# A decoder layer: weights converted in turn 0, and self-attention's sums over keys with the probabilities stationary

### What is the reference?

```python
x = x + self_attn(_layernorm(x), Wqkv_w, Wqkv_b)           # 16 heads of 32, rotary, causal
x = x + cross_attn(_layernorm(x), ctx_512, ctx_512)        # 32 query heads and 8 key heads of 16
x = x + ffn(_layernorm(x), gate_up_packed, gate_up_scales, down_packed, down_scales)

# self_attn, after qkv and the rotation of q and k
scores = jnp.einsum('bthd,bshd->bhts', q, k * scale) + causal_mask
attn = jax.nn.softmax(scores, axis=-1)
out = jnp.einsum('bhts,bshd->bthd', attn, v)               # the sums over keys

# ffn: 4-bit weights with a scale per 128 inputs, hidden width 1408, silu(gate) * up,
#      down projection, y / rms(y)
```

### Which lines change?

The sums over keys take, for each head, the 128x128 transposed probabilities as the stationary operand and stream that head's 32 columns of values and one column of ones. Their result has queries on partitions, with the denominator in column 32. The copies `o_t` and `den_t` and the transposes behind them are gone. The weight stage's work is done in turn 0, its barrier is gone, the three weight transfers are started by ScalarE, and the row of ones in `k_stack` is written by ScalarE. Unpacking moves to turns 0 to 3, 15 and 16, stands as one block at the start of VectorE's turn, and its scaling of the down rows goes to ScalarE. The statistics of the third layernorm are taken in an earlier turn, and the order of the pieces within a turn is different on every engine. The mask matmuls are as before.

```diff
-        BATCH_TURNS = (0, 1, 2, NB - 1, NB, NB + 1)
+        BATCH_TURNS = (0, 1, 2, 3, NB - 1, NB)
...
-        v = sb("v", [P, NH, HD], F32, tmp)
+        v = sb("v", [P, NH, HD + 1], F32, tmp)
...
# pe_turn
+            def self_sums(r, bank):
+                for i in range(8):
+                    h = 8 * r + i
+                    last = nc.tensor.matmul(bank[:, (HD + 1) * i:(HD + 1) * (i + 1)], prob[:, h // 4, h % 4, :], v[:, h, :],
+                                            start=True, stop=True)
+                last.then_inc(a2_pe.sem, 1)
...
             if exists(a):
-                pe.wait_ge(*a2_act.after(a, "e3"))
+                pe.wait_ge(*a2_act.after(a, "e1"))
                 pe.wait_ge(*last_user((a1_dve, a + 1, "bk"), (a2_dve, a - 1, "att")))
-                for j in range(4):
-                    for i in range(4):
-                        last = nc.tensor.matmul(q1[HD * i:HD * (i + 1), j * P:(j + 1) * P], v[:, 4 * j + i, :],
-                                                prob[:, j, i, :], start=True, stop=True, tile_position=(0, HD * i))
-                last.then_inc(a2_pe.sem, 1)
+                self_sums(0, q1)
+            if exists(c):
+                pe.wait_ge(*a3_dve.after(c, "m2"))
+                cross_scores(3)
+            if exists(a):
                 pe.wait_ge(*a2_act.after(a, "e3"))
                 pe.wait_ge(*(unpacked(t, "down") if batch(t) is not None else a2_act.after(a, "max")))
-                for j in range(4):
-                    for i in range(4):
-                        last = nc.tensor.matmul(t0[HD * i:HD * (i + 1), 0:P], ones_a[:, j, :],
-                                                prob[:, j, i, :], start=(j == 0), stop=(j == 3), tile_position=(0, HD * i))
-                last.then_inc(a2_pe.sem, 1)
-            if exists(c):
-                pe.wait_ge(*a3_dve.after(c, "m2"))
-                cross_scores(3)
-            if exists(a):
-                pe.wait_ge(*a2_act.after(a, "o"))
-                for j in range(4):
-                    last = nc.tensor.transpose(q1[:, j * P:(j + 1) * P], o_t[:, j, :], ident)
-                last.then_inc(a2_pe.sem, 1)
...
-                pe.wait_ge(*a2_act.after(a, "den"))
-                nc.tensor.transpose(t0[:, 0:P], den_t[:], ident).then_inc(a2_pe.sem, 1)
+                self_sums(1, t0)
...
# dve_turn
+            if batch(t) is not None:
+                dve.wait_ge(*i_words(batch(t)))
+                ...
+                codes(dve, batch(t), magnitude, sign, u_dve)
+            if first(t):
+                dve.wait_ge(loaded["x_first"], 16)
+                dve_stats(dve, 0, ln_dve, st1, mv1, var1)
+                dve_scale(dve, 0, ln_dve, ln_pool, z1[:], mv1, rstd1)
+                dve_weights(dve, 0)
...
-                dve.wait_ge(*a2_pe.after(a, "db"))
-                den = t0[:, 0:P].rearrange("p (i r) -> p i r", i=4)[:, :, 0:4].rearrange("p i j -> p j i")
-                nc.vector.reciprocal(inv1[:], den).then_inc(a2_dve.sem, 1)
-                dve.wait_ge(*a2_pe.after(a, "ob"))
+                dve.wait_ge(*a2_pe.after(a, "pv0"))
+                dve.wait_ge(*a2_pe.after(a, "pv1"))
                 dve.wait_ge(*a2_pool.after(a - 1, "x"))
+                halves = [bank[:, 0:8 * (HD + 1)].rearrange("p (h d) -> p h d", h=8) for bank in (q1, t0)]
+                for r in (1, 0):
+                    last = nc.vector.reciprocal(inv1[:, 8 * r:8 * (r + 1)], halves[r][:, :, HD])
+                last.then_inc(a2_dve.sem, 1)
                 dve.wait_ge(*a2_dve.after(a, "inv"))
-                nc.vector.tensor_tensor(att1[:], q1[:].rearrange("p (j i d) -> p j i d", j=4, i=4),
-                                        bc(inv1[:], 3, HD), ALU.mult).then_inc(a2_dve.sem, 1)
+                for r in (1, 0):
+                    nc.vector.tensor_tensor(att1[:, 8 * r:8 * (r + 1), :], halves[r][:, :, 0:HD],
+                                            bc(inv1[:, 8 * r:8 * (r + 1)], 2, HD), ALU.mult).then_inc(a2_dve.sem, 1)
...
# act_turn
-                nc.scalar.copy(o_t[:].rearrange("p j q -> p (j q)"), q1[:]).then_inc(a2_act.sem, 1)
...
-                nc.scalar.copy(den_t[:], t0[:, 0:P]).then_inc(a2_act.sem, 1)
...
# the weights, in turn 0 (act_weights and dve_weights likewise; called at three places of the turn)
+        def pe_weights(pe, part):
+            pe.wait_ge(loaded[("wq", "wk", "wv")[part]], 16)
+            for u in range(KD * part, KD * (part + 1)):
+                if u >= 4:
+                    pe.wait_ge(*w_dve.after(0, f"w{u - 4}"))
+                for t in range(KD):
+                    last = nc.tensor.transpose(banks[4 + u % 4][:, t * P:(t + 1) * P],
+                                               raw_w[:, KD * part + t, u % KD * P:(u % KD + 1) * P], ident)
+                last.then_inc(w_pe.sem, 1)
...
# program of VectorE, program of ScalarE
-                nc.vector.memset(k_stack[3 * HD:3 * HD + 1, :, :], 1.0).then_inc(pads_zeroed, 1)
+                for part, name in enumerate(("wq", "wk", "wv")):
+                    act.dma_start(raw_w[:, KD * part:KD * (part + 1), :],
+                                  wqkv[part * D:(part + 1) * D, :].rearrange("(t p) e -> p t e", p=P)).then_inc(loaded[name], 16)
+                act.wait_ge(loaded["consts"], CONSTS)
+                nc.scalar.activation(k_stack[3 * HD:3 * HD + 1, :, :], bc(ident[3 * HD:3 * HD + 1, :], 1, NH),
+                                     ACT.Copy, bias=1.0, scale=0.0).then_inc(pads_zeroed, 1)
```

More of the change, by code:

```diff
@@ L97, with __init__ @@
     AHEAD = 3
-    def __init__(self, sem, names, ahead=AHEAD, unit=1):
+    def __init__(self, sem, names, ahead=AHEAD, unit=1, first=0):
         self.sem = sem
@@ L103, in __init__ @@
         self.unit = unit
+        self.first = first
         assert len(set(self.names)) == len(self.names)
@@ L109, in after @@
     def after(self, b, name):
-        count = (b + self.ahead) * len(self.names) + self.names.index(name) + 1
+        count = (b - self.first + self.ahead) * len(self.names) + self.names.index(name) + 1
         return self.sem, count * self.unit
@@ L185, in tiles_of, with first_tile, i_words, codes @@
             return min(2, IT - 2 * i)
+        def first_tile(i):
+            return 2 * i
+        def i_words(i):
+            return loaded[f"words{i % 2}"], i // 2 * WORDS + tiles_of(i) * WORDS // 2
+        def codes(dve, i, magnitude, sign, steps):
+            n = tiles_of(i)
+            half_words = words[:, 2 * (i % 2):2 * (i % 2) + n].bitcast(U16)
+            planes = code[:, 0:n].rearrange("p w n k l -> p (w n) k l")
+            for k in range(4):
+                if k:
+                    dve.wait_ge(*steps.after(i, f"code{k - 1}"))
+                left = 9 - 4 * k
+                shift = ALU.logical_shift_left if left >= 0 else ALU.logical_shift_right
+                nc.vector.tensor_scalar(magnitude[:, 0:n], half_words, abs(left), 0x0E00, shift, ALU.bitwise_and).then_inc(steps.sem, 1)
+                nc.vector.tensor_scalar(sign[:, 0:n], half_words, 12 - 4 * k, 0x8000, ALU.logical_shift_left, ALU.bitwise_and).then_inc(steps.sem, 1)
+                dve.wait_ge(*steps.after(i, f"sign{k}"))
+                nc.vector.tensor_tensor(planes[:, :, k, :], magnitude[:, 0:n].rearrange("p w (n l) -> p (w n) l", l=P // 4),
+                                        sign[:, 0:n].rearrange("p w (n l) -> p (w n) l", l=P // 4), ALU.bitwise_or).then_inc(steps.sem, 1)
@@ L187, in load_words, with down_rows @@
+        def down_rows(rows, w, tile):
+            for n in range(KD):
+                last = nc.scalar.activation(rows[:, w, n, :].rearrange("p (l k) -> p k l", k=4), code[:, w, 2 * KD + n].bitcast(F16),
+                                            ACT.Copy, scale=s_dn[:, tile, n:n + 1])
+            return last
         def load_words(sp, i):
             for w in range(tiles_of(i)):
-                sp.dma_start(words[:, w, 0:2 * D // 8].rearrange("p (w c) -> p w c", w=2), gu_tiles[2 * i + w]).then_inc(loaded["words"], 16)
@@ L190, in load_words @@
[L190 to L251, removed]
@@ L322, in decoder_layer @@
         a4_pool = Steps(sem("a4_pool"), "v x")
-        u_dve = Steps(sem("unpack_dve"), "magnitude0 sign0 code0 magnitude1 sign1 code1 magnitude2 sign2 code2 magnitude3 sign3 code3 rows0 rows1")
-        u_pe = Steps(sem("unpack_pe"), "gu0 down0 gu1 down1")
-        u_act = Steps(sem("unpack_act"), "gu0 down0 gu1 down1")
+        u_dve = Steps(sem("unpack_dve"), "magnitude0 sign0 code0 magnitude1 sign1 code1 magnitude2 sign2 code2 magnitude3 sign3 code3")
+        u0_pe = Steps(sem("unpack0_pe"), "down gu")
+        u1_pe = Steps(sem("unpack1_pe"), "down gu")
+        u0_act = Steps(sem("unpack0_act"), "rows down gu")
+        u1_act = Steps(sem("unpack1_act"), "rows down gu")
+        u_pe, u_act = (u0_pe, u1_pe), (u0_act, u1_act)
         shift_row = Steps(sem("shift_row"), "self", unit=16)
@@ L344, in unpacked @@
         def unpacked(t, part):
```

(184 more changed lines are left out.)

247 lines of the change are left out of this document (114 added, 133 removed).

### Where does the old version spend its time?

The page is one execution under the profiler, slowest core; times in us unless marked ns, Lnnn a source line. Parts: engine busy times, 40 slices in busy tenths (PEclk is TensorE's granted clock), DMA queues, the critical chain, the costliest instruction groups (busy, mean ns, idle before and its releaser), DMA issues. The chain is left out here.

```text
span 809.7 us, 16403 instructions
## 1 busy us (share of the span) xinstructions
PE 721.3 (89%) x5774; PEld 411.8 (51%) x5774; DVE 576.7 (71%) x977; ACT 438.0 (54%) x695; POOL 368.8 (46%) x389
## 2 busy tenths in 40 slices
PE   4587999999999999999896564988999989999997
PEld 3255555555655555555463331323555545555575
DVE  4698977788877878777888863766865776655631
ACT  3144666666566666566564623676445654554441
POOL 0224334443434444344432311799655656566551
PEclk9799999999999999999997766999999999999999
DMA  8600000000000000000000000000000000000111
GB/s 279 211 9 3 12 2 2 1 0 1 1 0 1 0 1 1 0 1 1 2 11 5 4 1 0 2 0 1 0 1 1 1 0 18 36 0 1 40 57 61
DMA packets 17336, 15.53 MB, mean 19 GB/s; under 512 B 10751, under 2 KB 11018, under 8 KB 17294
## 3 DMA queue, kind: packets, MB, share of 16 engines
q1 hardware_dynamic: 17294, 14.98, 5.9%
HBM read 10.59 MB, written 4.19 MB: 18 GB/s over the span
## 5 line engine op out<-in xcount | busy, mean ns | idle before, releaser
L1231 DVE SCALAR_TENSOR_TENSOR gate<-bank,s_gu,gate 128x512 f32<-128x512 f32 x132 | 99.0, 750 | 83.4 <-PE bank L1193 68.7
L1192 PE MATMUL bank<-w_high,v_gu 128*128 128x512 f16 x352 | 136.5, 388 | 11.1 <-DVE w_low L654 4.4
L1193 PE MATMUL bank<-w_low,v_gu 128*128 128x512 f16 x352 | 134.4, 382 | 0.0
L703 DVE TENSOR_REDUCE xneg_max<-bank 128x8 f32<-128x1024 f32 x64 | 78.3, 1224 | 13.2 <-PE bank L416 12.5
L860 ACT ACTIVATE xprob<-bank 128x1024 f32<-128x1024 f32 x64 | 65.6, 1026 | 34.1 <-PE bank L423 34.1
L1192 PEld LDWEIGHTS bank<-w_high,v_gu 128*128 128x128 f16 x352 | 34.4, 98 | 92.1 <-DVE gate L1231 25.0
L1349 POOL TENSOR_TENSOR up_last<-up,up_last 128x512 f32<-128x512 f32 x44 | 56.7, 1289 | 52.5 <-ACT up_last L1269 52.5
L1269 ACT ACTIVATE up_last<-bank,s_gu 128x512 f32<-128x512 f32 x44 | 30.4, 690 | 91.4 <-PE bank L1193 91.4
L1157 PE MATMUL bank<-wd_high,h_high 128*128 128x512 f32 x132 | 75.6, 573 | 2.7 <-DVE gate L1231 2.7
L659 POOL TENSOR_TENSOR rstd<-var,neg_half 128x1 f32<-128x1 f32 x40 | 23.5, 588 | 118.5 <-DVE var L621 118.5
L371 PE MATMUL bank<-w_high,z_high 128*128 128x512 f16 x192 | 75.2, 392 | 1.5 <-DVE z_low L744 1.5
(11 more groups left out here) (149 smaller groups left out, 1625.9 us busy)
## 6 DMA issues: line engine op xcount, KB each, us to landing
out<-ctx_all SPq DMA_DIRECT2D x16, 256.0 KB, 2.0
x_all<-in_x SPq DMA_DIRECT2D x1, 3584.0 KB, 21.1
raw_w<-in_L_attn_Wqkv_w SPq DMA_DIRECT2D x3, 1024.0 KB, 8.7
bias<-in_L_attn_Wqkv_b SPq DMA_DIRECT2D x1, 768.0 KB, 12.7
words<-in_L_ffn_gate_up_packed SPq DMA_DIRECT2D x11, 64.0 KB, 2.1
x_all<-in_x SPq DMA_DIRECT2D x1, 512.0 KB, 11.7
xq_stack<-xmax_rows SPq DMA_DIRECT2D x32, 4.0 KB, 1.7
words<-in_L_ffn_down_packed SPq DMA_DIRECT2D x11, 32.0 KB, 2.2
```

Source lines behind the costliest of these rows:

```text
L703: nc.vector.tensor_reduce(xneg_max[:].rearrange("p (u h) -> p u h", u=2)[:, :, XG * j:XG * (j + 1)], x01[:].rearrange("p (u g k) -> p u g ...
L1192: nc.tensor.matmul(unit_bank(n, m)[:], values, z_high[:, n % 2, g, :], start=True, stop=False)
L1193: nc.tensor.matmul(unit_bank(n, m)[:], values, z_low[:, n % 2, g, :], start=False, stop=True).then_inc(t_pe.sem, 1)
L1231: nc.vector.scalar_tensor_tensor(acc[:, slot, :], unit_bank(n, m)[:], s_gu[:, w * IT:(w + 1) * IT, :][:, it, g:g + 1], acc[:, slot, :], AL ...
```

### How long did it take before?

| | before |
|---|---|
| median of 3 runs | 810.04 us (809.83 to 815.39) |
| profiled execution, its own time | 812.14 us |
| its span | 809.7 us |
| PE busy | 721.3 us (89%) |
| PEld busy | 411.8 us (51%) |
| DVE busy | 576.7 us (71%) |
| ACT busy | 438.0 us (54%) |
| POOL busy | 368.8 us (46%) |
| one steady turn: `L588` starts at 216.16 and again at 240.82 | 24.66 us |
| PE busy from 100 to 400 us | 292.9 of 300 us |
| PE busy from 430 to 510 us | 48.7 of 80 us |

### Faster or slower?

Run time went up by 4.1%.

The changed kernel is slower: a median of 844.92 us (836.66 to 847.34, 4 runs) against 809.93 us (808.51 to 815.39, 4 runs), a ratio of 1.041 (95% interval 1.033 to 1.048). The forecast was 790 us. The profiled execution took 845.26 us, its span is 843.2 us. Of the changed kernel's four runs three took 844.58 to 847.34 us at a mean granted clock of 0.925 to 0.932, and one took 836.66 us at 0.948.

What follows compares the result with a forecast made beforehand. TensorE was taken to bound the steady turns. From 810 us, 8 came off for the sums over keys, 10 for the start and 2 for moved unpacking and scaling, giving 790 us, range 774 to 808.

Steps and rivals of the forecast that it cites:

- TensorE sets the pace in the steady turns: Steady turns, one every 24.66 us: TensorE is hardly ever idle, so only TensorE time counts there.
- The removed work is 2.49 us a turn: Old sums over keys with the ones, 1.89 us, plus transposes back, 0.60 us, hold TensorE 2.49 us a turn.
- 32 loads of 61 ns, 1.95 us a turn, a gain of 8 us: New sums: 32 loads at 61 ns take 1.95 us a turn, gaining 0.5 us a turn, 8 us in 16.
- The loads overlap: New sums: about 61 ns of a full 128-column load is real loading; the rest overlaps.
- The start, 10 us: Before the first projection: converting weights inside turn 0 removes the weight stage's barrier, unpacking runs while weights land; gain 10 us.
- Unpacking in one piece costs part of 2 us back: VectorE's unpacking in one piece ahead of the low part costs back part of the 2 us gain.
- Moving a batch from the drain to turn 3 is part of the 2 us: Moving an unpacking batch from drain to turn 3, with down rows scaled on ScalarE, should give 2 us.
- The slower end, 844 us: If loads don't overlap, sums take 5.4 us a turn: 46 us more, less 12 of start and drain; slower 0.09.

### Why was the prediction wrong?

The kernel was forecast 20 us faster and became 35.0 us slower. The main cause is the new sums over keys: putting the old ones back into the changed kernel took it from 844.9 to 826.4 us, 18.5 of the 35.0, and putting the new ones alone into the kernel before cost 37.5 us there. The second is the unpacking in one block at the head of VectorE's turn: in pieces again, with the old sums and with ScalarE's scaling of one tile's down rows moved later, the kernel took 812.45 us, another 14.0 less. What is left of the change costs 2.5 us. These steps were taken one after the other; the parts don't add up in every order, as the 37.5 shows. Against the forecast, the sums missed by 26.5 us (8 to be gained, 18.5 lost) and all the rest by 28.5 (12 to be gained, 16.5 lost).

- **TensorE sets the pace in the steady turns.** Held. In ten steady turns TensorE was busy 243.3 of 246.5 us before and 262.7 of 267.5 us after, and a turn grew from 24.65 to 26.75 us. ScalarE had less to do there than before (149.4 against 156.5 us), VectorE more (208.9 against 196.6), and neither was near the span.
- **The removed work is 2.49 us a turn.** Held, as the holding time of those rows; the old sums put back show the same pieces.
- **32 loads of 61 ns, 1.95 us a turn, a gain of 8 us.** The step that failed. The prediction took the difference in length between two rows of loads (94 ns for 32 columns, 140 ns for 128) as the price of 96 columns, so 61 ns for 128, and let the rest of each load overlap with something else. A record took 113 ns and a turn's sums 3.61 us, so 1.12 us a turn were lost where 0.5 was to be gained. The price stood in the work that was removed: its five transposes, each with a load of 128 float32 columns, held TensorE 0.60 us, 120 ns each, and 32 records at that pace are 3.84 us, an estimate near the 3.61 measured. How long a load's record lasts (140 ns for a transpose, 197 ns for the new sums) told the pace in neither case.
- **The loads overlap.** Held in part. Loads and streams run beside each other: with 132 columns streamed instead of 33 a record took 119 ns instead of 113. But the load is then what remains, and it takes the 113 ns, not 61. The Trainium skill, "TensorE: Matmul & The Clock Gate", section "The mechanism", says that a load is pulled ahead of running matmuls where the row groups don't conflict or where it goes to the background weight buffer, and then that loads overlap with running matmuls only where their row groups differ. These two share all rows, and the measurement decides against the "only": 99 more columns in series would have cost over 40 ns (512 columns take 0.22 us here), not 6.
- **The clock.** Not in the sum at all. In seven of the ten steady turns (26.6 to 28.2 us) the granted clock fell to 0.50 in the second half of the sums or just behind it; in three (about 25.95 us) it stayed full. With the old sums back a steady turn took 25.18 us at a full clock. So of the 15.7 us that the new sums cost in ten steady turns, about 8 are their loads and about 8 the clock, an estimate from turns of 25.18, 25.95 and, in the mean, 26.75 us. With 132 columns per load the clock stayed at 1.00 in all ten and the kernel took 836.6 us, 8.3 less, in spite of 0.2 us more a turn.
- **The start, 10 us.** Failed; the term was put there without a sum. The block of unpacking waited for its 4-bit words until 16.1 us, while the wide transfers ran, and ended at 21.0; the first layernorm stood behind it, and the first projection began at 27.85 us instead of 28.67. Turn 1 reached its transpose of the row maxima 1.2 us later than before. With the old sums and the unpacking in pieces it got there 5.5 us earlier than before; so about half of the 10 was there to be had, and the block took 4.7 of it.
- **Unpacking in one piece costs part of 2 us back.** Failed, by far: 14.0 us. The prediction named the low part of the tokens behind the block but gave TensorE's wait for it no price. With the old sums and the block, TensorE waited 16.1 us in four places for that low part, and behind one such wait matmuls of 512 columns started 0.42 us apart, the pace of 1.2 GHz.
- **Moving a batch from the drain to turn 3 is part of the 2 us.** Failed. The drain did become 3.6 us shorter, from turn 16 to the feed-forward part. But with the old sums and the block, putting the batches back into their old turns took 1.0 us off the time: turns 1 to 4 became 8.4 us shorter, turns 14 to 16 and the drain together 5.5 us longer. What the scaling on ScalarE gave was not separated.
- **The slower end, 844 us.** The number was met by luck. Loads that don't overlap were to cost 5.4 us a turn, with the 12 us of start and drain still gained. The sums cost 3.6 us a turn, and the clock, the block and the missing gain made up the rest.

What stays open: the steady turns with the old sums still take 25.18 us, 0.5 more than before. In ten of them TensorE waits 6.8 us in 10 places for the transfer of the row of maxima; the ten before have no such wait, and 1.5 us for the low part. The difference is about the 5.2 us that ten turns lost, but no run took this wait away. Also open is why turns 1 to 4 still take 7.1 us more than before with the old sums and the unpacking in pieces. Nor was the unpacking in pieces tried together with the new sums.

### What carries over to other kernels?

Swapping the operands of these matmuls moved their cost from streamed columns to loaded ones. Before doing it for many small matmuls, price a record by the distance from start to start of rows whose load has the same type and width (120 ns for the float32 transposes here), not by the difference in length between two rows, and count the records that float32 makes (two per matmul here, with a load each). The stretch of loads cost twice here, about 8 us in ten turns for itself and about 8 us by the clock in and behind it; look at the granted clock behind such a stretch. And a block of work on an engine with time to spare is not free if it stands ahead of the one small thing the busy engine waits for: here it cost 14.0 us.

### What did the runs show of the hardware?

- Loads of 128 float32 columns for the new sums went at a pace of 113 ns per record with 33 columns streamed, and 119 ns with 132; five float32 transposes with loads as wide held 120 ns each. In float16, with one record per head and its load 96 ns long, the pace was about 27 ns. Halving the width of the type made the same sums eight times shorter.
- Streaming four times as many columns, three quarters of them useless, made the kernel 8.3 us faster from median to median. The granted clock over the ten steady turns was 0.95 with 33 columns and 1.00 with 132, which is 2.4 GHz throughout.
